# Who brings the single rows: ScalarE takes 104 of 128 from SyncE in a graph network's edge passes

### What is the reference?

```python
def _gine_conv(x, src, dst, e, W1, b1, W2, b2):     # twice (passes conv0, conv1)
    msg = relu(x[src] + e)                          # e = relu(edge_weight @ W_l0 + b_l0) @ W_l1 + b_l1
    h = x + segment_sum(msg, dst, 12500)
    return relu(relu(h @ W1 + b1) @ W2 + b2)
...
# pass "last": 3*96 inputs, of which the part of x[row] is multiplied per node before the gather
message = concatenate([x[row], x[col], edge_feat], axis=1)
message = _mlp(message, W_msg, b_msg, g_msg, beta_msg)   # relu, then batch norm
agg = segment_sum(message, col, 12500)
return agg + node_feat
```

### What was edited?

ScalarE brings rows 0 to 103 of the hand tile: it loads its own copy of the row addresses at chunk 0 of a round, reads eight of them into registers at every second chunk, and issues four rows at each of the chunks 1 to 26, after the other work of the chunk. SyncE keeps rows 104 to 127, eight with slab 1 and sixteen with slab 2. A row is now 384 bytes in all passes (it was 384, 389 and 388), and the two spare columns behind a gather buffer go. Ahead of an index tile's reload SyncE waits once for VectorE's count of added chunks, where it waited for seven DMA counts.

```diff
-HAND = [(V - 1, T - 1, ((1, 0, 48), (2, 48, 96), (3, 96, P)))]
+HAND = [(V - 1, T - 1, ((1, 104, 112), (2, 112, P)))]
 HAND_OF = {"conv0": 1, "conv1": 1, "last": 1}
-ROW_BYTES = {"conv0": 384, "conv1": 389, "last": 388}
-SPARE = 2
+ROW_BYTES = {"conv0": 384, "conv1": 384, "last": 384}
+ACT_TILE, ACT_FROM, ACT_ROWS, ACT_CHUNKS, ACT_LOADS = 0, 0, 4, range(1, 27), 8
+SPARE = 0
...
+        hand_act = sb("hand_act", [1, P], I32)
...
+                def load_act_places(act, k):
+                    if split_edges and opening(k):
+                        act.wait_ge(s["hand_kept"], 16 * (len(HAND) + 2))
+                    act.dma_start(hand_act[:, ACT_FROM:P], hand_at[ACT_TILE:ACT_TILE + 1, bass.ds(k * P + ACT_FROM, P - ACT_FROM)]
+                                  ).then_inc(s["act_idx"], 16)
...
+                def act_rows(act, k, q):
...
+                    slab, t, _ = HAND[ACT_TILE]
+                    if q == 0:
+                        load_act_places(act, k)
+                    if q not in ACT_CHUNKS:
+                        return
+                    n = (q - ACT_CHUNKS[0]) * ACT_ROWS
+                    at = ACT_FROM + n
+                    if n == 0:
+                        act.wait_ge(s["act_idx"], 16 * (k + 1))
+                        act.nop(nofuse=True)
+                        if not opening(k):
+                            act.wait_ge(s["add"], Q * (k - 1) + NC_ * slab + t // CH + 1)
+                            act.nop(nofuse=True)
+                    if n % ACT_LOADS == 0:
+                        _, places_act[0] = nc.values_load_multi_w_load_instructions(
+                            hand_act[0:1, at:at + ACT_LOADS], engines=(mybir.EngineType.Activation,), min_val=0, max_val=4 * C * (NPAD - 1),
+                            skip_runtime_bounds_check_because="src names rows of the table, and the padding its last one")
+                    to = got[slab][:].bitcast(U8)
+                    for p in range(at, at + ACT_ROWS):
+                        place = places_act[0][(p - ACT_FROM) % ACT_LOADS]
+                        act.dma_start(to[p:p + 1, 4 * t * C:4 * t * C + ROW_B],
+                                      bytes_of[bass.ds(place, ROW_B)].unsqueeze(0)).then_inc(s[f"hand{ACT_TILE}"], 16)
...
                     def landed(k, j):
 
-                        for g in range(len(GROUPS)):
-                            sp.wait_ge(s[f"got{j}{g}"], 16 * len(pool_tiles(HANDS, j, g)) * k)
-                            sp.nop(nofuse=True)
+                        sp.wait_ge(s["add"], Q * (k - 1) + NC_ * (j + 1))
+                        sp.nop(nofuse=True)
...
+                    plan += [(0, lambda k, q: act_rows(act, k, q))]
                     staged(act, ITERS, Q, plan, ahead=(lambda k: copy_piece(act, k)) if split_edges else None,
                            start=START, side=node_stages(act))
```

More of the change, by code:

```diff
@@ L600, in fetch_rows @@
                             load_hand(sp, h, k + 1)
+                def load_act_places(act, k):
[3 more added lines that the diff above has]
+                                  ).then_inc(s["act_idx"], 16)
+                places_act = [None]
+                def act_rows(act, k, q):
+                    if HANDS <= ACT_TILE:
+                        return
[3 more added lines that the diff above has]
+                    if q not in ACT_CHUNKS:
+                        return
+                    n = (q - ACT_CHUNKS[0]) * ACT_ROWS
[15 more added lines that the diff above has]
+                                      bytes_of[bass.ds(place, ROW_B)].unsqueeze(0)).then_inc(s[f"hand{ACT_TILE}"], 16)
                 w_hid = w_hid1 if last else w_hid0_at if stats else w_hid0
```

### Where does the old version spend its time?

How to read it: one execution, slowest core, us unless ns; L and a number is a source line. 1 busy time by engine, 2 the same in 40 slices (tenths; PEclk the granted TensorE clock), 3 DMA queues, 4 the chain that set the end, 5 groups by cost and what they waited for, 6 DMA issues and landing times. The chain is left out here.

```text
span 12181.7 us, 190388 instructions
## 1 busy us (share of the span) xinstructions
PE 9506.2 (78%) x34164; PEld 6792.1 (56%) x34164; DVE 7496.1 (62%) x15605; ACT 4875.7 (40%) x11020; POOL 9067.9 (74%) x9632
## 2 busy tenths in 40 slices
PE   5877777777777788889889889977777767767777
PEld 3655555555555555566666666655555555555555
DVE  5544444444444555566666666667777777777777
ACT  2333333333333334444444444444444444444444
POOL 6777777777777777777777777767777777777776
PEclk9999999999999655555555555555555555555555
DMA  3222222222222222222222222222222222222222
GB/s 95 46 48 47 48 49 48 48 49 48 49 48 48 67 52 51 53 56 56 56 56 56 55 56 57 55 53 52 52 53 53 54 52 52 54 52 52 54 52 55
DMA packets 606182, 650.35 MB, mean 53 GB/s; under 512 B 437595, under 2 KB 438200, under 8 KB 604745
## 3 DMA queue, kind: packets, MB, share of 16 engines
q0 software_dynamic: 306528, 471.44, 19.6%
q1 hardware_dynamic: 247141, 144.42, 5.2%
q10 hardware_dynamic: 51712, 27.54, 0.8%
HBM read 604.78 MB, written 39.45 MB: 53 GB/s over the span
## 5 line engine op out<-in xcount | busy, mean ns | idle before, releaser
L1383 PE MATMUL ps_pre<-w_e,conv_hid 97*128 97x96 f32 x12896 | 3266.7, 433 | 1175.5 <-DVE conv_part L667 1163.5
L1383 PEld LDWEIGHTS ps_pre<-w_e,conv_hid 97*128 97x128 f32 x12896 | 2873.6, 326 | 1920.3 <-issue 1313.5
L1383 PE MATMUL ps_pre<-last_w_q,last_hid 128*128 128x96 f32 x6448 | 1629.1, 432 | 1094.4 <-issue 497.7
L1383 PEld LDWEIGHTS ps_pre<-last_w_q,last_hid 128*128 128x128 f32 x6448 | 1440.0, 327 | 1479.5 <-issue 753.8
L649 ACT ACTIVATE conv_part<-ps_pre 128x384 bf16<-128x384 f32 x1736 | 815.9, 470 | 3527.2 <-DVE ps_pre L708 3522.5
L285 POOL DMA_INDIRECT early_got<-p_rows,early_idx x1612 | 1521.1, 944 | 553.9 <-issue 488.0
L285 POOL DMA_INDIRECT early_got<-h_rows,early_idx x1612 | 1524.1, 945 | 526.5 <-issue 485.1
L285 POOL DMA_INDIRECT early_got<-in_x_rows,early_idx x1612 | 1525.1, 946 | 524.5 <-issue 443.1
L673 PE MATMUL ps_win<-conv_part,conv_hot 128*112 128x288 bf16 x6448 | 1904.1, 446 | 0.6 <-DVE conv_part L667 0.5
L285 POOL DMA_INDIRECT last_got<-p_rows,early_idx x1581 | 1493.0, 944 | 481.9 <-issue 440.1
L285 POOL DMA_INDIRECT conv_got<-h_rows,early_idx x1581 | 1492.2, 944 | 481.9 <-issue 436.8
(11 more groups left out here) (256 smaller groups left out, 10739.0 us busy)
## 6 DMA issues: line engine op xcount, KB each, us to landing
conv_got<-in_x_rows SPq DMA_DIRECT2D x3968, 0.4 KB
conv_got<-h_rows SPq DMA_DIRECT2D x3968, 0.4 KB
last_got<-p_rows SPq DMA_DIRECT2D x3968, 0.4 KB
conv_row<-ea_parts SPq DMA_DIRECT2D x372, 84.5 KB
last_row<-ea_parts SPq DMA_DIRECT2D x372, 84.5 KB
early_got<-in_x_rows,early_idx POOLq DMA_INDIRECT x1612
early_got<-h_rows,early_idx POOLq DMA_INDIRECT x1612, 2.5
early_got<-p_rows,early_idx POOLq DMA_INDIRECT x1612, 2.5
```

Of the source, the lines that this page charges most:

```text
L1383: mm = pe.matmul(ps["pre"][q % 2][:, t * C:(t + 1) * C], hid[q % 2][0:P if last else C1, t * P:(t + 1) * P], w_q[j % U][:, c * C:(c + 1) * ...
```

### What were the times without the change?

| | |
|---|---|
| measured, median of 3 | 12,181.55 us (12,178.15 to 12,194.47) |
| profiled execution | 12,183.46 us, span 12,181.7 us |
| TensorE matmul busy | 9,506.2 us (78%) |
| GpSimd busy | 9,067.9 us (74%) |
| VectorE busy | 7,496.1 us (62%) |
| ScalarE busy | 4,875.7 us (40%) |
| granted TensorE clock, mean | 0.667 |

### What did the forecast say?

GpSimd was taken to bound the kernel: 9,576 gathers at 1.25 us, 11,970 of 12,182 us. Adding 43 us, about 0.7 us a round lost in the later 62 rounds, gave 12,225 us, range 12,160 to 12,450 us.

### What happened to the run time?

Slower: a run takes 0.85% more time than it did.

The changed kernel takes 12,285.87 us (median of 8, 12,280.46 to 12,290.08) against 12,179.72 us for the kernel before (8 runs): ratio 1.0085, 95% interval 1.0074 to 1.0096. It is 106 us slower.

What follows compares the result with a forecast made beforehand.

Steps and rivals of the forecast that it cites:

- GpSimd sets the time and its stream is unchanged: On GpSimd: gathers fill 11,970 of 12,182 us; all 103 a round stay, only some tens of microseconds of waits could go.
- The count given, 9,576 gathers: On GpSimd, whole run: 9,576 gathers at 1.25 us each make 11,970 of the 12,182 us.
- the first pass has more slack and only the later two lose: By pass: some 20 us a round slack in second and third, more in the first; loss only in later 62 rounds.
- most rows are absorbed, with some 0.7 us a round lost in the later 62 rounds: Second and third passes, at node stages and two-tile chunks: four rows meet only 2.5 us of gathers, 43 us lost.
- The rows of a chunk were put at 1.65 us: On ScalarE, between message and next hidden copy: four rows at 0.41 us in 26 of 28 chunks, 43 us a round.
- SyncE's relief is worth little: On SyncE: row issue takes 53 us of a round of some 128, and its new single wait is off the path.
- its rival of a few waits less on SyncE's queue: Rows fall wholly into ScalarE's waits for VectorE while fewer SyncE transfers drop a few waits: 12,170 us; chance of faster 0.13.

### Why was the prediction partly right?

The change made the kernel 106 us slower (ratio 1.0085, interval 1.0074 to 1.0096); 12,225 us was predicted, slower by 43 us, and the range of 12,160 to 12,450 us held the 12,286 us. That it did is luck in the main: 72.5 us of the loss fell in the pass that was to lose nothing, from a cause that had no term in the sum.

**The main cause** of the outcome is a longer program loop, not the time of the rows. The rows take ScalarE's loop of one round in the first pass from 197 to 423 listed instructions. The branch that returns to its start then takes 2.7 us instead of 0.2, in 27 rounds, while packets appear on the instruction queue, which had none between 1,500 and 3,500 us before. It stands ahead of a copy on the path to GpSimd's next gather: 2.4 us a round, some 66 of the 72.5 us that the first pass lost. The 47.5 us of the second pass have a cause of their own, told below. With eight satisfied semaphore waits a chunk on ScalarE in place of any row, the first pass of the kernel before grew from 4,019.9 to 4,085.6 us with the same 2.46 us gap; with a 1.34 us copy a chunk, time without length, it took 4,017.2 us. This agrees with the Trainium skill, Runtime: NRT & Kernel Launch, section "Instruction fetch mechanics": "A taken branch whose target isn't in the current 2-page window forces a DMA fetch of the target page before execution can continue". It puts the window at 512 instructions in blocks of 256. Here, returns over 175 to 259 listed ScalarE instructions took 0.2 us and over 345 to 515 they took 2.4 to 3.0, but over 281 they took 2.7 and over 285 and 307 only 0.2, so length alone does not decide in between.

**That GpSimd sets the time and its stream is unchanged** was right. A gather took 945 ns before and after, and the loss is idle time of GpSimd, above all its wait for TensorE (231.1 us ahead of the early buffers, 92.8 before). The count given, 9,576 gathers, should be 9,579 (103 a round, 93 rounds); nothing hangs on it.

**That the first pass has more slack and only the later two lose** was the step that failed. It counted VectorE's wait for gathered rows as a reserve for the whole round. The delay fell at a place that could not draw on it, the start of a round, where the split of the edge attributes holds VectorE for 3.1 us behind ScalarE's copy. The program's length had no term in the sum.

**That most rows are absorbed, with some 0.7 us a round lost in the later 62 rounds,** had the mechanism right for the second pass and the size wrong: 2.0 us in each round with node stages, 47.5 us in the pass. The rows of a chunk were put at 1.65 us; they hold ScalarE 0.95 or, with the register load of 0.73 us, 1.94 us from the message to the next copy, so it was the room that was put too high and not the price of a row. VectorE's wait for ScalarE's features rose from 503.6 to 1,309.5 us. With ScalarE held by plain copies of 1.17 and 2.15 us in turn and no row the second pass took 4,041.8 us, near the 4,050.6 us of the changed kernel; with two rows a chunk instead of four it took 3,986.6. Doses between were not tried. With the first pass's rows alone put back this pass took 4,048.0 us and with all rows put back 3,994.1, both at 947 ns a gather: the rows cost 54 us. The copies cost 55 us over the half dose, both at 944 ns. Up to 9 us of the changed kernel, which is that much longer than the one with copies, stay unexplained. How much the slow return, which both kernels have in these rounds, adds once ScalarE is full was not separated.

**The third pass**, forecast to lose, is 14.0 us shorter. It is shorter by 10.9 us with all rows on SyncE, and by 19 us in the two kernels that had this pass's rows there at 944 ns a gather, so this is no gain of the rows' new place. ScalarE's return over 486 listed instructions took 2.5 us in this pass too (0.2 before), and against those two the pass is only 5 us longer.

**"SyncE's relief is worth little"** held for the rows: with all 128 back on SyncE, 0.41 us each, the kernel took 12,170.33 us against 12,203.92 before. But that kernel also shows that the one wait, the 384-byte rows and the dropped spare columns bring 34 us, which the forecast had at nothing (its rival of a few waits less on SyncE's queue, 12,170 us, had some 12). The Trainium skill, Trainium Kernel Development and Optimization, section "Key Constraints", says that issuing from several engines "only saves the sequencer's issue time"; the traces agree, and the saved time was SyncE's, who had it to spare.

### What carries over to other kernels?

When unrolled work is moved to another engine inside a loop, count that engine's instructions as well as its time, and look at what it does right after the branch back: a gap called issue at the first operation of a round, with packets on the instruction queue, is the sign. Place what other engines wait for away from that point, or keep the loop short. And work put into an engine's idle time is free up to a limit, then not at all: 52 rows a round cost nothing in the second pass here and 104 cost 2 us a round, so try half the dose before giving the idea up.

### What was not expected of the hardware?

- A return to the start of a loop took 0.2 us, or 2.4 to 4.2 us with instruction packets of 8,192 bytes on their way. In the kernel before, SyncE's took 3.2 to 4.2 us in six rounds of the first pass and 0.2 us in the twenty returns of a later loop with the same 372 listed instructions. The same cost is free (SyncE), or 2.4 us a round (ScalarE, first pass), by what stands behind it.
- The return is read at the loop's own next instruction. In the third pass VectorE, with 382 listed instructions, starts a waiting instruction from ahead of the branch 0.3 us behind it, and the loop's own next one only 2.7 to 3.1 us behind.
- Reading eight addresses from SBUF into ScalarE's registers took 0.73 us, as much as three row issues of 0.23 us.
